# Flamingo block on eight cores: identity made on chip, first loads reordered, attention maxima in halves, second norm token-major

**Profile.** One profiled execution on the slowest core, in us unless ns is written; L12 is line 12 of the kernel. 1 busy time (PEld: TensorE's weight loads), 2 busy tenths in 40 slices (PEclk: granted clock), 3 DMA queues, 4 the chain that ended last, 5 costly groups with the idle time before them and its releaser, 6 DMA issues.

```text
span 83.5 us, 1873 instructions; the slowest of 8 cores (81.7 to 83.6 us)
## 1 busy us (share of the span) xinstructions
PE 69.7 (83%) x587; PEld 61.2 (73%) x587; DVE 45.8 (55%) x130; ACT 39.6 (47%) x90; POOL 23.7 (28%) x25
## 2 busy tenths in 40 slices
PE   0975985988761999935999999999999999999940
PEld 1934973476560879935999988888899999999820
DVE  2151067957987041446488996275326756361870
ACT  0601689719630522543979555767565444441200
POOL 5300012473992000000068916164636200000000
PEclk9999999999985555696599999999999999999997
DMA  0989999999981000000000000000000000000001
GB/s 0 234 139 314 300 286 308 309 351 363 353 321 68 8 0 0 0 0 0 8 0 0 0 0 0 4 0 8 0 0 0 0 0 0 8 0 0 0 0 63
DMA packets 2312, 7.19 MB, mean 86 GB/s; under 512 B 384, under 2 KB 1280, under 8 KB 2304
## 3 DMA queue, kind: packets, MB, share of 16 engines
q1 hardware_dynamic: 1728, 6.83, 26.3%
q10 hardware_dynamic: 576, 0.26, 1.3%
HBM read 6.95 MB, written 0.13 MB: 85 GB/s over the span
## 4 chain that ended last, share of the span: by engine, by line
PE 69%; DVE 11%; DMA 6%; issue 5%; ACT 4%; SPq 1%; DVEq 0%; ACTq 0%
PE bank L590 36%; PE bank L585 10%; PE bank L587 10%; PE bank L586 10%; DMA a_sb<-in_a 6%; DVE w_hi L425 4%; PE bank L595 2%; DVE wpg L428 1%; DVE rden L438 1%; PE bank L628 1%; DVE m_t L416 1%; DVE acc L548 1%; SPq L205 1%; ACT kln L264 0%; SPq L204 0%
## 5 line engine op out<-in xcount | busy, mean ns | idle before, releaser
L219 POOL TENSOR_TENSOR w_lo<-w_raw,w_hi 128x512 fp32r<-128x512 f32 x16 | 20.9, 1314 | 31.2 <-ACT w_hi L252 29.1
L585 PE MATMUL bank<-x2h,w_hi 128*128 128x256 f32 x64 | 20.7, 323 | 0.7 <-DVE x2l L457 0.7
L532 DVE SCALAR_TENSOR_TENSOR hf<-bank,b_sb,hf 128x256 f32<-128x256 f32 x32 | 13.9, 478 | 12.6 <-PE bank L587 10.7
L330 ACT ACTIVATE hf<-bank,b_sb 128x256 f32<-128x256 f32 x32 | 13.4, 471 | 12.9 <-PE bank L587 10.6
L586 PE MATMUL bank<-x2h,w_lo 128*128 128x256 f32 x64 | 18.5, 290 | 0.0
L587 PE MATMUL bank<-x2l,w_hi 128*128 128x256 f32 x64 | 18.5, 290 | 0.0
L590 PE MATMUL bank<-hf,w_raw 128*128 128x256 f32 x64 | 16.1, 384 | 0.0
L585 PEld LDWEIGHTS bank<-x2h,w_hi 128*128 128x128 f32 x64 | 12.7, 198 | 1.2 <-issue 0.8
L586 PEld LDWEIGHTS bank<-x2h,w_lo 128*128 128x128 f32 x64 | 12.7, 199 | 0.2
L587 PEld LDWEIGHTS bank<-x2l,w_hi 128*128 128x128 f32 x64 | 12.6, 197 | 0.0
L590 PEld LDWEIGHTS bank<-hf,w_raw 128*128 128x128 f32 x64 | 11.3, 189 | 1.4
(11 more groups left out here) (130 smaller groups left out, 86.7 us busy)
## 6 DMA issues: line engine op xcount, KB each, us to landing
w_raw<-in_w SPq DMA_DIRECT2D x8, 768.0 KB, 14.9
a_sb<-in_a SPq DMA_DIRECT2D x1, 206.0 KB, 3.8
a_sb<-in_a SPq DMA_DIRECT2D x1, 128.0 KB, 5.0
out_T<-acc SPq DMA_DIRECT2D x1, 128.0 KB, 1.8
b_sb<-in_b ACTq DMA_DIRECT2D x1, 120.0 KB, 4.0
b_sb<-in_b ACTq DMA_DIRECT2D x1, 64.0 KB, 2.4
a_sb<-in_a SPq DMA_DIRECT2D x1, 64.0 KB, 2.2
wp_sb<-in_b ACTq DMA_DIRECT2D x4, 16.0 KB
```

The source lines that it names most:

```text
L219: nc.gpsimd.tensor_tensor(w_lo[:, e, s], w_raw[:, e, s], w_hi[:, e, s].bitcast(f32), ALU.subtract).then_inc(lo_done[e], 1)
L330: nc.scalar.activation(hf[:, t % FFB, k * T:(k + 1) * T], up[t][:, k * T:(k + 1) * T], ACT.Silu, bias=b1[:, 2 * t + k:2 * t + k + 1]).then ...
L532: ve.scalar_tensor_tensor(out=hf[:, t % FFB, s], in0=gate[t][:, s], scalar=b3[:, 2 * t + k:2 * t + k + 1], in1=hf[:, t % FFB, s], op0=ALU. ...
L585: nc.tensor.matmul(dst, a_hi, b_hi, start=start, stop=False)
```

**Starting point.**

| what | value |
|---|---|
| device time, median of 3 runs | 85.85 us |
| device time of the profiled execution | 85.45 us |
| spans of its eight cores | 81.7 to 83.6 us |
| busy TensorE matmul, VectorE, ScalarE, GpSimd | 69.7, 45.8, 39.6, 23.7 us |
| granted TensorE clock, mean of a core | 0.913 to 0.959 |
| bytes moved by DMA on a core | 7.19 MB |

**Task.**

```python
x = x + tanh(g_xattn) * xattn(layernorm(x), ctx)     # x: 16 x 128 x 128, ctx: 16 x 77 x 128
x = x + tanh(g_ffn) * ffn(layernorm(x))

def xattn(x, ctx):                                   # 16 heads of 8
    q = rmsnorm(split(x @ Wq), q_gamma)
    k = rmsnorm(split((ctx @ Wkv)[keys]), k_gamma); v = split((ctx @ Wkv)[values])
    return join(softmax(q @ k.T / sqrt(8)) @ v) @ Wproj

def ffn(x):                                          # 8 experts, the best 2 by a softmax of x @ Wg + bg
    out = 0
    for e in range(8):
        h = silu(x @ W1[e] + b1[e]) * (x @ W3[e] + b3[e])      # 128 -> 512
        out += combine[:, e] * (h @ W2[e] + b2[e])             # combine is 0 off the best 2
    return out
```

**Change tried.**

- The identity matrix is no longer loaded: GpSimd writes ones and selects the diagonal.
- The projection weights and the context come in one load with rows of 2,160 bytes, then the tokens, then the small tensors, then four loads of the output projection, then the expert weights, all issued by SyncE. ScalarE issues only the load of the two gates, and takes their tanh at the start.
- The squares of the reciprocal roots in the query and key norms go from ScalarE to GpSimd.
- The maxima of the first batch are turned in two halves, so that two groups of heads can go on to their exponentials without the other two.
- VectorE rounds the weights of one expert between the two softmax divisions; before, it rounded those of two experts ahead of the first. GpSimd has two experts' low parts before the expert products, instead of three.
- The second norm puts tokens on the partitions: ScalarE squares and sums along a row, GpSimd raises the sums to the power of -0.5, VectorE scales, and TensorE transposes back. The logarithm, the exponential and the refining step of that norm are gone, and so is a table load between.
- The router's logits come behind the first pair of expert products instead of ahead of it.
- The numbers of filler matmuls are 12, 8, 3, 2 and 6 at five places, where they were 10, 4, 4, 4, 3 and 6 at six.

The core of the diff:

```diff
-A_COLS = dict(wq=D, wkv=2 * D, ctxT=NB * KP, xT=T)
-B_COLS = dict(ident=P, gq=HD, gk=HD, bg=EXPERTS, iota=EXPERTS, sel_e=EXPERTS, wg=EXPERTS, b1=UNITS, b3=UNITS,
-              b2=D, wp=D)
+A_COLS = dict(wkv=2 * D, ctxT=NB * KP, wq=D, xT=T)
+B_COLS = dict(gq=HD, gk=HD, bg=EXPERTS, iota=EXPERTS, sel_e=EXPERTS, wg=EXPERTS, b1=UNITS, b3=UNITS, b2=D,
+              wp=D)
...
-            sp.dma_start(a_sb[:, 0:KV_AT], in_a[:, 0:KV_AT]).then_inc(wq_in, 16)
-            sp.dma_start(a_sb[:, KV_AT:XT_AT], in_a[:, KV_AT:XT_AT]).then_inc(kv_in, 16)
+            sp.dma_start(a_sb[:, 0:XT_AT], in_a[:, 0:XT_AT]).then_inc(a_in, 16)
             sp.dma_start(a_sb[:, XT_AT:A_W], in_a[:, XT_AT:A_W]).then_inc(xT_in, 16)
+            sp.dma_start(b_sb[:, :], in_b[:, 0:WP_AT]).then_inc(b_in, 16)
+            for i in range(BLK):
+                sp.dma_start(wp_sb[rows(i), :], in_b[:, WP_AT:B_W].rearrange("(r i d) c -> i r d c", r=ROWG, i=BLK)[i]
+                             ).then_inc(wp_in, 16)
             for e in range(EXPERTS):
                 sp.dma_start(w_raw[:, e, :], in_w[e, :, :]).then_inc(w_in[e], 16)
...
-            nc.gpsimd.memset(m_t[:, :, :], 0.0).then_inc(pool_init, 1)
+            nc.gpsimd.memset(ident, 1.0).then_inc(one_done, 1)
+            pool.wait_ge(one_done, 1)
+            nc.gpsimd.affine_select(ident, ident, [[-1, P]], ALU.is_equal, 0.0, base=0, channel_multiplier=1).then_inc(id_done, 1)
+            nc.gpsimd.memset(neg_half[:, :], -0.5).then_inc(half_done, 1)
+            nc.gpsimd.memset(m_t[:, :, :], 0.0).then_inc(mt_init, 1)
...
+            pool.wait_ge(ky_done, 1)
+            nc.gpsimd.tensor_tensor(kt[:, :], ky[:, :], ky[:, :], ALU.mult).then_inc(kt_done, 1)
+            for b in range(NB):
+                pool.wait_ge(qy_done, b + 1)
+                nc.gpsimd.tensor_tensor(qt[:, b, :], qy[:, b, :], qy[:, b, :], ALU.mult).then_inc(qt_done, 1)
             pool.wait_ge(kn_done, 1)
             pool.wait_ge(row_done, 1)
             nc.gpsimd.tensor_tensor(kbd[:, 1, :, :], kn[:, KEYS:NK].unsqueeze(1).to_broadcast([P, BLK, KEYS]),
                                     of_row[:, :].unsqueeze(2).to_broadcast([P, BLK, KEYS]), ALU.mult).then_inc(kbd1_done, 1)
-            for e in range(EXPERTS):
-                if e == EARLY:
-                    pool.wait_ge(x2l_done, NB)
+            for k in range(NCH):
+                split_lo(0, k)
+            pool.wait_ge(hi_done[2], NCH)
+            for k in range(NCH):
+                split_lo(1, k)
+            pool.wait_ge(half_done, 1)
+            for b in range(NB):
+                pool.wait_ge(csum_done, b + 1)
+                nc.gpsimd.tensor_tensor(rx[:, b:b + 1], csum[:, b:b + 1], neg_half[:, :], ALU.pow).then_inc(rx_done, 1)
+            pool.wait_ge(x2l_done, NB)
+            for e in range(2, EXPERTS):
...
-            act.dma_start(b_sb[:, 0:P], in_b[:, 0:P]).then_inc(id_in, 16)
-            act.dma_start(b_sb[:, P:WP_AT], in_b[:, P:WP_AT]).then_inc(b_in, 16)
             act.dma_start(gates[:, :], in_g).then_inc(g_in, 16)
+            nc.scalar.preload_act_table_set("exp_and_others")
+            act.wait_ge(g_in, 16)
+            nc.scalar.activation(gates[:, :], gates[:, :], ACT.Tanh).then_inc(tanh_done, 1)
             nc.scalar.preload_act_table_set("natural_log_exp_and_others")
-            for i in range(BLK):
-                act.dma_start(wp_sb[rows(i), :], in_b[:, WP_AT:B_W].rearrange("(r i d) c -> i r d c", r=ROWG, i=BLK)[i]
-                              ).then_inc(wp_in, 16)
...
-            nc.scalar.preload_act_table_set("exp_and_others")
-            act.wait_ge(g_in, 16)
-            nc.scalar.activation(gates[:, :], gates[:, :], ACT.Tanh).then_inc(tanh_done, 1)
...
-            act.wait_ge(mT_full, 1)
-            nc.scalar.copy(mS[:, 0, :], mT_ps).then_inc(mS_done[0], 1)
-            for b in range(NB):
-                act.wait_ge(score_full, ROWG * (b + 1))
-                for r in range(ROWG):
-                    nc.scalar.activation(probs[:, b, r, :], score[b][r][0:KEYS, :], ACT.Exp).then_inc(probs_done, 1)
+            def prob(b, r):
+                act.wait_ge(score_full, nth(b, r) + 1)
+                nc.scalar.activation(probs[:, b, r, :], score[b][r][0:KEYS, :], ACT.Exp).then_inc(probs_done, 1)
+
+            def max_rows(h):
+                act.wait_ge(mT_full, h + 1)
+                nc.scalar.copy(mS[half(h), 0, :], mT_ps[0][half(h), :]).then_inc(mS_done, 1)
+
+            max_rows(0)
+            prob(0, 0)
+            max_rows(1)
+            for r in range(1, ROWG):
+                prob(0, r)
+            for r in range(ROWG):
+                prob(1, r)
 
             def square(b):
                 act.wait_ge(c_full, b + 1)
-                nc.scalar.activation(csq[:, b, :], c_ps[b], ACT.Square).then_inc(csq_done, 1)
-
-            def root(b):
-                act.wait_ge(var_full, b + 1)
-                nc.scalar.activation(cln[:, b, :], var_ps[b], ACT.Ln, bias=bias_x[:, 0:1]).then_inc(cln_done, 1)
-                act.wait_ge(cln_done, b + 1)
-                nc.scalar.activation(cy[:, b, :], cln[:, b, :], ACT.Exp, scale=-0.5).then_inc(cy_done, 1)
-                act.wait_ge(cy_done, b + 1)
-                nc.scalar.activation(ct[:, b, :], cy[:, b, :], ACT.Square).then_inc(ct_done, 1)
+                nc.scalar.activation(csq[:, b, :], c_eps[b], ACT.Square, accum_out=csum[:, b:b + 1]).then_inc(csum_done, 1)
 
             def x2_high(b):
-                act.wait_ge(x2_done, b + 1)
-                nc.scalar.copy(x2h[:, cols(b)], x2[:, b, :]).then_inc(x2h_done, 1)
+                act.wait_ge(x2T_full, b + 1)
+                nc.scalar.copy(x2h[:, cols(b)], x2T_ps[b]).then_inc(x2h_done, 1)
 
             square(0)
-            nc.scalar.preload_act_table_set("natural_log_exp_and_others")
-            root(0)
+            x2_high(0)
             square(1)
-            x2_high(0)
-            root(1)
             x2_high(1)
...
+            largest(0, 0)
+            largest(0, 1)
+            largest(1, 0)
+            largest(0, 2)
+            largest(0, 3)
+            for r in range(1, ROWG):
+                largest(1, r)
+            dve.wait_ge(mT_full, 3)
+            ve.tensor_copy(mS[:, 1, :], mT_ps[1]).then_inc(mS1_done, 1)
...
+            def hi(e):
                 dve.wait_ge(w_in[e], 16)
                 for k in range(NCH):
                     ve.tensor_copy(w_hi[:, e, piece(k)], w_raw[:, e, piece(k)]).then_inc(hi_done[e], 1)
+
+            hi(1)
...
+            divide(0)
+            hi(2)
+            divide(1)
...
             def normed(b):
-                dve.wait_ge(cy_done, b + 1)
-                ve.scalar_tensor_tensor(out=cg[:, b, :], in0=c_ps[b], scalar=-0.5, in1=cy[:, b, :],
-                                        op0=ALU.mult, op1=ALU.mult).then_inc(cg_done, 1)
-                dve.wait_ge(ct_done, b + 1)
-                ve.scalar_tensor_tensor(out=cu[:, b, :], in0=var_ps[b], scalar=LN_EPS, in1=ct[:, b, :],
-                                        op0=ALU.add, op1=ALU.mult).then_inc(cu_done, 1)
-                dve.wait_ge(cu_done, b + 1)
-                dve.wait_ge(cg_done, b + 1)
-                ve.scalar_tensor_tensor(out=x2[:, b, :], in0=cu[:, b, :], scalar=-3.0, in1=cg[:, b, :],
-                                        op0=ALU.add, op1=ALU.mult).then_inc(x2_done, 1)
+                dve.wait_ge(rx_done, b + 1)
+                ve.tensor_scalar(xn[:, b, :], c_ps[b], rx[:, b:b + 1], float(D) ** 0.5, ALU.mult, ALU.mult).then_inc(xn_done, 1)
+
+            def x2_copy(b):
+                dve.wait_ge(x2h_done, b + 1)
+                ve.tensor_copy(x2[:, b, :], x2T_ps[b]).then_inc(x2_done, 1)
 
             def x2_low(b):
                 dve.wait_ge(x2h_done, b + 1)
-                ve.tensor_tensor(x2l[:, cols(b)], x2[:, b, :], x2h[:, cols(b)].bitcast(f32),
+                ve.tensor_tensor(x2l[:, cols(b)], x2T_ps[b], x2h[:, cols(b)].bitcast(f32),
                                  ALU.subtract).then_inc(x2l_done, 1)
 
             normed(0)
             x2_low(0)
+            x2_copy(0)
             normed(1)
             x2_low(1)
+            x2_copy(1)
...
             def centered(b):
-                mm(c_ps[b], center[:, :], xT[:, cols(b)], stop=False)
+                mm(c_ps[b], xT[:, cols(b)], center[:, :], stop=False, skip_group_check=True)
+                mm(c_eps[b][:, D:D + 1], mean_w[:, :], eps_root[:, :], start=False, skip_group_check=True)
                 pe.wait_ge(oT_done, b + 1)
                 pe.wait_ge(wpc_done, 1)
-                mm(c_ps[b], wpc[:, :], oT[:, b, :], start=False).then_inc(c_full, 1)
-
-            def variance(b):
-                pe.wait_ge(csq_done, b + 1)
-                mm(var_ps[b], mean_w[:, :], csq[:, b, :]).then_inc(var_full, 1)
+                mm(c_ps[b], oT[:, b, :], wpc[:, :], start=False, skip_group_check=True).then_inc(c_full, 1)
+
+            def turn_x2(b):
+                pe.wait_ge(xn_done, b + 1)
```

(215 more changed lines are left out.)

11 lines of the change are left out of this document (4 added, 7 removed).

**Estimate beforehand.** It took a chain of small dependent steps up to about 39 us as the bound, with expert products behind at full clock. Terms 1.5, 2.0, 0.5, 0.5, 1.0 less 0.7 sum to 4.8 us: 81.0 us, range 78.0 to 84.2.

**After the run.** The kernel now needs 4.4% more time.

The changed kernel takes 89.55 us, the median of 4 runs (89.24 to 89.74), against 85.72 us before (4 runs, 85.34 to 86.06). The ratio is 1.0444, with a 95% interval of 1.0384 to 1.0503: it is slower. In some executions of these kernels the cores of one die run longer at a lower clock; the runs without that are called undisturbed, and the ratios are formed from them alone. In the profiled execution the spans of the eight cores lie between 82.7 and 87.8 us where they lay between 81.7 and 83.6 us; the device time follows the slowest core.

A forecast was written before the change was run, and what follows sets the result against it.

The forecast's parts named there:

- the later logits: At the router, whose last step TensorE already waits for: logits coming later give back about 0.7 us.
- a denser middle: Small matmuls behind the middle, at granted clock 0.50: keeping part of the full clock there gives 0.5 us.
- The earlier tokens: Token load at the start: with fewer, longer rows in front of it, it arrives 1.5 us earlier.
- The end of the norm: Second batch, logarithm to low part: 2.8 us becomes about 1.8 us, which gives 1.0 us.
- The prediction's rival: GpSimd's power takes 2 us per batch behind low parts; expert products start late, slow: about 87.5 us; slower's chance 0.07.
- VectorE in the middle: Middle of the chain: one expert's weight rounding and the projection's scaling leave it or find room, 2.0 us.
- the halved maxima: Maxima of the first batch, turned in two halves: may give 0.5 us.

**Why the prediction was wrong.**

**The main cause.** The prediction said 81.0 us; it took 89.55 us. Two terms of its sum failed. The first made the kernel slower than before: that the later logits, ahead of a router for which TensorE already waits, give back about 0.7 us. They cost about 4 us. The second took away most of the gain: that a denser middle gives 0.5 us by a fuller clock. The clock fell earlier instead; filler matmuls that took this fall away made the kernel 5.0 us faster, and 2.8 us faster with the logits put back (two undisturbed runs each). On the first, moving the two logit products behind the first pair of expert products, in the old kernel and with nothing else changed, made it 89.34 us, 1.0399 of the kernel before (1.0347 to 1.0451); putting them ahead again in the changed kernel made it 85.36 us instead of 89.55 us.

**Why 0.7 us became 4.** The prediction looked at the last step of the router only, and not at where its chain begins. From VectorE's first step on the logits to the transpose of the router's result on TensorE it is 10.6 us; in between, VectorE's router steps stand in one queue with its products for three expert pairs. That length is 10.57 to 10.60 us on all sixteen cores of the changed kernel and of the old kernel with the logits moved. In the kernel before, the chain began 0.53 us ahead of the first expert product on every core (38.44 against 38.97 us on core 3), and most of it ran while TensorE was busy. In the changed kernel the logits wait for the twelve products of the first pair, and the chain begins 2.1 us behind the first expert product on cores where that pair runs at full clock and up to 3.7 us behind it where the clock is low. So the transpose, 10.0 to 10.3 us behind the first expert product before, came 12.7 to 14.3 us behind it. The SiLUs were late as well: ScalarE executes the logits' exponential, and then a table load of 1.28 us, ahead of all of them, and the first one starts 5.65 us behind the first expert product on the slowest core, where it was 1.82 us. What that adds to the router's chain is little, since VectorE waits 0.2 us for the first SiLU in both kernels. TensorE then waits 2.3 us at the router, where it waited up to 0.9 us, and on three of the eight cores the clock is low for a while behind that; there the rest of the kernel takes 35.9 us instead of 34.3 to 34.6 us. The Trainium skill, TensorE: Matmul & The Clock Gate, "Architectural detail: the array is 16× 32×32, not 1× 128×128", says that ScalarE's queue is strictly first in, first out; the trace agrees, with the SiLU 0.02 us behind the table load and 4.4 us behind its own data.

**The gain in front of it.** The prediction summed 5.5 us for an earlier start of the expert products. Measured over the cores, the median start went from 38.74 to 36.44 us, 2.3 us, and the latest from 39.0 to 38.4 us. Of its terms:

- The earlier tokens gave about the estimated 1.5 us: the centering product of the tokens starts at a median of 5.55 us over the cores instead of 7.20 us, 1.65 us earlier (1.1 us on core 4, 2.2 us on core 3).
- The end of the norm gave the estimated 1.0 us: from the second batch's square to the end of its low part it took 37.68 - 34.95 = 2.73 us instead of 38.53 - 34.74 = 3.79 us. The prediction's rival feared that the power on GpSimd would take 2 us per batch and stand behind low parts of weights. It takes 0.55 us for 128 x 1 elements. It did stand behind such parts on core 4, where these ended at about 30.05 us and the power began then; TensorE waited 2.5 us for the scaled tokens there and on five other cores. On the slowest, core 5, it waited 0.7 us. So that half of the rival was real, but it did not set this time; what it costs on the other cores was not tried.
- What VectorE in the middle (2.0 us) and the halved maxima (0.5 us) gave cannot be told apart, because the term for the clock had the wrong sign. The prediction counted 0.5 us for more of the full clock in the middle. Instead the clock fell at 12.2 to 14.6 us on all eight cores and stayed at the 1.2 GHz level for about 10 us on six of them, and until 35 and 36 us on cores 5 and 6; in the kernel before it fell at 24.5 to 27.5 us. Ahead of the fall TensorE waits 1.8 us for VectorE's key blocks. With 14 more filler matmuls in that gap the fall did not come there, the expert products started at a median of 33.13 us, and two undisturbed runs took 84.78 and 84.36 us. So 3.3 us of the forecast gain were lost to the clock, and up to 5.0 us of the time. The gap is not the whole reason: TensorE waited 0.3 to 1.8 us at that place in the kernel before, and on the two cores with 1.8 and 1.7 us the clock did not fall until 25.7 and 27.2 us. What else in the changed middle makes the difference stays open.

**What the two losses make together.** With the logits put back and the filler added, two undisturbed runs took 82.90 and 82.21 us, 7.0 us less than the changed kernel. The logits put back alone brought 4.2 us and the filler alone 5.0 us, so either edit is enough for a time no longer than before, the two losses overlap by about 2 us, and with the filler in place the order of the logits costs about 2.0 us. The rest of the change, with the filler, was thus worth about 3.2 us against the 85.72 us before, where the forecast's terms without the logits sum to 5.5 us. Why the length of the low clock differs so much from core to core was not settled, and which of the moved steps brings the early fall of the clock was not tried one by one.

**What to carry to other kernels.**

A small product that is moved out of the way of a large one is not priced by its own length or by its last reader: follow its first reader on every engine, and measure the chain that begins there. Here 10.6 us of router steps began with the logits, and TensorE waited for their end. When a chain of small steps is tightened, look at the gaps on TensorE, try filler matmuls in them, and read the granted clock on all cores, because the slowest of them sets the time.

**What the runs showed of the hardware.**

- The cores of one execution of the changed kernel, with the same instructions, differ by 5.1 us (82.7 to 87.8 us), in the order of their mean granted clock almost throughout (0.932 to 0.845); before, they differed by 1.9 us.
- In the changed kernel a wait of 1.8 us on TensorE was followed by the lower level of the clock 1.2 to 2.6 us after its end, on every core, and filling it kept the clock up. Waits of 1.8 and 1.7 us at the same place in the kernel before, on cores 5 and 6, were not followed by it: the clock was 1.00 up to 25.7 and 27.2 us. A wait of that length can go with a fall, but does not bring it by itself.
- The granted clock of a row can read 1.00 where TensorE runs at half pace: on core 3 of the kernel before, equal 128 x 128 products start 0.43 us apart up to 11.4 us, on core 5 0.22 us apart, with 1.00 in the rows of both.
- The low level can last while TensorE reads as busy throughout: on core 5 of the changed kernel it was busy for 6.00, 8.00 and 5.30 us of three stretches of that length, at 0.55, 0.50 and 0.50.
- The Trainium skill, ScalarE: Activation LUTs, "What ACT_TABLE_LOAD costs", gives about 1,283 ns for a table load and about 1,380 ns more for a drain. The load of 1.28 us agrees; the next function started 0.01 to 0.02 us behind it, so no drain is seen here.
- A GpSimd power of 128 x 1 elements takes 0.55 us, hardly dearer than its multiplication of 128 x 154 elements at 0.44 us.
